# Down sums, rank copies and state sums moved by one tick in a fused attention, scan and FFN kernel

### What does this kernel compute?

```python
x = _layernorm(x + attn(x))            # linear attention, the kernel's first phase
x = _layernorm(x + ffn0(x))            # silu(x W1) * (x W3), Hadamard, W2
x = _layernorm(x + scan(x))            # selective scan, below
x = _layernorm(x + ffn1(x))            # silu(gate) * up, w_down

deltaBC = x @ W_bc.T                   # rank (64), B (32) and C (32) parts
delta = softplus(rank @ W_dt.T + b_dt)
h = exp(delta_t * A) * h + (delta_t * x_t) * B_t     # for every token, 512 features x 32 states
y_t = sum over states of h * C_t ;  result y + x * D
```

### What was edited?

The VectorE add of a down product (`ADD_AT`) goes one tick behind the product's last piece, except for the two units whose down products stand alone; the norms' squares, sums and scalings behind it move with it, and four norms scale two slices a tick in place of one. ScalarE copies the rank product one tick behind it for all tiles but the first, and TensorE waits for each slice of x by itself ahead of its part of the rank product. `LAG` goes from 5 to 4, so that TensorE's state sum of four steps stands one tick sooner, and `leave`, VectorE's taking of a finished `scan_y`, stands at step 5 of the next output (two ticks behind its last sum, two ahead of the next output's first) in place of step 7.

```diff
--- before.py
+++ after.py
@@ -850,13 +850,14 @@
     if u_ <= LAST_UNIT:
         for i_, pos_ in enumerate(pos for pos in range(PIECES) if pos not in down_at_):
             put(t_ + pos_, "gate_up", u_, i_)
-ADD_AT = {tick: key for key, tick in DOWN_END.items()}
+ADD_TICK = {key: tick + (key[0] + 1 not in ALONE) for key, tick in DOWN_END.items()}
+ADD_AT = {tick: key for key, tick in ADD_TICK.items()}
 
 
 NORM_TILE = (2, 3, 0, 1, 0, 2, 3, 1, 0, 2, 1, 3, 2, 3)
 NORM_SCRATCH = (1, 1, 0, 1, 1, 0, 1, 1, 0, 0, 1, 1, 0, 0)
 PASSES_BEFORE_NORM = (0, 0, 1, 2, 2, 3, 4, 4, 5, 5, 6, 6, 7, 7)
-NORM_WIDE = (2, 2, 2, 1, 1, 1, 1, 1, 1, 1, 1, 2, 2, 2)
+NORM_WIDE = (2, 2, 2, 2, 1, 2, 2, 1, 1, 1, 1, 2, 2, 2)
 NORM_BEFORE_FFN = (None, None, 0, 1, 4, 7, 9, 11)
 NORM_AFTER_SCAN = NORM_BEFORE_FFN[NT:]
 NORM_BEFORE_SCAN = (2, 3, 5, 6)
@@ -866,8 +867,8 @@
 PASS_BEFORE = {e: p for es, first in ((NORM_BEFORE_SCAN, 0), (NORM_AT_END, NT)) for p, e in enumerate(es, first)}
 MEAN_PARTS_TICK = {0: 9, 1: 16, 4: 269, 7: 449, 9: 537, 11: 662}
 MEAN_TICK = {0: 9, 1: 16, 4: 273, 7: 453, 9: 541, 11: 662}
-VAR_PARTS_TICK = (12, 19, 105, 209, 281, 305, 401, 461, 497, 549, 593, 665, 689, 777)
-VAR_TICK = (12, 19, 105, 211, 283, 307, 403, 465, 499, 551, 595, 665, 691, 777)
+VAR_PARTS_TICK = (12, 19, 105, 210, 281, 306, 402, 461, 498, 549, 594, 665, 690, 777)
+VAR_TICK = (12, 19, 105, 212, 283, 308, 404, 465, 500, 551, 596, 665, 692, 777)
 SPLIT_TICK = (FIRST_TICK, 36, 163, 282, 374, 469, 556, 667)
 RANK_TICK = (108, 216, 312, 408)
 DT_TICK = ((110, 116, 118, 120), (221, 225, 229, 233), (317, 321, 325, 329), (413, 417, 421, 425))
@@ -898,7 +899,7 @@
 CENTRE_AT, SQUARE_AT, SCALE_AT, FIRST_SQUARE = {}, {}, {}, {}
 for e_, w_ in enumerate(NORM_WIDE):
     if e_ in ZERO_MEAN:
-        squares_ = [DOWN_END[PASS_BEFORE[e_] * UNITS + UNITS - 1, k] + 1 for k in range(KD)]
+        squares_ = [ADD_TICK[PASS_BEFORE[e_] * UNITS + UNITS - 1, k] + 1 for k in range(KD)]
     else:
         squares_ = stretch(MEAN_TICK[e_] + 3 - w_ + (w_ == 1), w_)
         for k_, tick_ in enumerate(stretch(MEAN_TICK[e_] + 1, w_)):
@@ -911,6 +912,7 @@
 SCALE_TICK_END = {e: VAR_TICK[e] + 1 + (KD - 1) // w for e, w in enumerate(NORM_WIDE)}
 SPLIT_AT = {b_ + k_: (p_, k_) for p_, b_ in enumerate(SPLIT_TICK) if p_ for k_ in range(KD)}
 RANK_AT = at_tick(RANK_TICK)
+RANK_COPY_AT = {tick + (t > 0): t for t, tick in enumerate(RANK_TICK)}
 DT_AT = at_tick_by_m(DT_TICK)
 STATES_AT = at_tick_by_m(STATES_TICK)
 SIZE_AT, INPUT_AT, HIGH_AT, DELTA_STORE_AT, REST_AT, MID_AT, LOW_AT, PARTS_STORE_AT = (
@@ -1010,7 +1012,7 @@
     w2x = nc.dram_tensor("w2_split", (2, UNITS, KD, P, HC, 2, P), F32, kind="Internal").ap()
     parts_d = nc.dram_tensor("delta_x_parts", (NO, P, 3, TT), BF16, kind="Internal").ap()
     delta_d = nc.dram_tensor("delta", (NO, QB * QD, JB, TT), F32, kind="Internal").ap()
-    ND, NU, NB, NH, NC_, NR, LAG = 2, 2, 2, 6, 7, 6, 5
+    ND, NU, NB, NH, NC_, NR, LAG = 2, 2, 2, 6, 7, 6, 4
     W13, RH = 2, 6
     with ExitStack() as ctx:
         p = Prog(nc, ctx)
@@ -1333,8 +1335,8 @@
                     if half == 0:
                         pe.wait_ge(s_const, 112)
                         pe.wait_ge(s_bank[0], TURN["rank", t])
-                        pe.wait_ge(s_x, KD * NORM_BEFORE_SCAN[t] + KD)
                     for k in range(2 * half, 2 * half + 2):
+                        pe.wait_ge(s_x, KD * NORM_BEFORE_SCAN[t] + k + 1)
                         mm = pe.matmul(bank[:, :], wall[:, k, :], x[:, k, tok(t)], start=(k == 0), stop=(k == KD - 1))
                     if half:
                         mm.then_inc(s_rm, 1)
@@ -1580,8 +1582,8 @@
                         var_parts(VAR_PARTS_AT[tick])
                     if tick in VAR_AT:
                         inverse_root(VAR_AT[tick])
-                    if tick in RANK_AT:
-                        rank_copy(RANK_AT[tick])
+                    if tick in RANK_COPY_AT:
+                        rank_copy(RANK_COPY_AT[tick])
                     if tick in STATES_AT:
                         states_copy(*STATES_AT[tick])
                     if tick in DT_AT:
@@ -1722,7 +1724,7 @@
                         hidden(HIDDEN_AT[tick])
                     if tick in ADD_AT:
                         add(*ADD_AT[tick])
-                    if SPO <= s < STEPS and s % SPO == 7 or s == STEPS + 5:
+                    if SPO <= s < STEPS and s % SPO == LAG + 1 or s == STEPS + LAG:
                         leave(s // SPO - 1)
                     for e, k in CENTRE_AT.get(tick, ()):
                         centre(e, k)
```

### Where does the old version spend its time?

How to read it: one execution, slowest core, us unless ns; L and a number is a source line. 1 busy time by engine, 2 the same in 40 slices (tenths; PEclk the granted TensorE clock), 3 DMA queues, 4 the chain that set the end, 5 groups by cost and what they waited for, 6 DMA issues and landing times. The chain is left out here.

```text
span 1965.8 us, 27715 instructions
## 1 busy us (share of the span) xinstructions
PE 1795.6 (91%) x9472; PEld 1148.9 (58%) x9472; DVE 1339.4 (68%) x1665; ACT 989.5 (50%) x1671; POOL 1281.8 (65%) x987
## 2 busy tenths in 40 slices
PE   7898898689989999888899899989999999999998
PEld 5566665457755555444555555555555555556886
DVE  2524324332229889779988998789999999994322
ACT  5344242565455556455656555565665556443212
POOL 4534541146427999679987998779888798893111
PEclk9999999899988999999999999999999999999999
DMA  6432422558847778668776877568778677874652
GB/s 235 140 124 92 136 80 76 183 192 284 294 155 261 276 256 281 211 203 282 254 249 226 283 259 255 200 211 289 225 259 293 228 258 258 282 266 140 209 193 98
DMA packets 159292, 427.37 MB, mean 217 GB/s; under 512 B 30992, under 2 KB 54160, under 8 KB 158768
## 3 DMA queue, kind: packets, MB, share of 16 engines
q1 hardware_dynamic: 159152, 425.60, 63.9%
HBM read 356.34 MB, written 69.21 MB: 216 GB/s over the span
## 5 line engine op out<-in xcount | busy, mean ns | idle before, releaser
L1794 POOL TENSOR_TENSOR h_times_c<-h_states,c_rep 128x512 f32<-128x512 f32 x512 | 667.7, 1320 | 163.7 <-PE scan_y L1393 137.5
L1551 ACT ACTIVATE decay<-delta_on_states,a_neg 128x512 f32<-128x512 f32 x512 | 353.8, 693 | 381.4 <-DVE h_states L1697 365.2
L1760 POOL TENSOR_TENSOR h_lo<-silu_in_h_lo,h_hi 128x512 fp32r<-128x512 f32 x128 | 168.0, 1313 | 200.6 <-ACT h_hi L1461 200.3
L1677 DVE TENSOR_TENSOR d_b<-du_spread,b_rep 128x512 f32<-128x512 f32 x384 | 255.9, 666 | 19.1 <-PE du_spread L1384 18.7
L84 PE MATMUL gate<-x_hi,w 128*128 128x512 f32 x512 | 247.5, 483 | 14.8 <-DVE w L1629 6.9
L1697 DVE TENSOR_TENSOR_SCAN h_states<-decay,h_last,d_b 128x512 f32<-128x512 f32 x192 | 245.4, 1278 | 8.8 <-ACT decay L1551 2.2
L1384 PE MATMUL du_spread<-stack,selectors 96*128 96x512 bf16 x512 | 202.7, 396 | 47.7 <-DVE d_b L1677 26.9
L1697 DVE TENSOR_TENSOR_SCAN h_states<-decay,d_b 128x512 f32<-128x512 f32 x192 | 233.8, 1218 | 17.6 <-ACT decay L1551 11.4
L84 PE MATMUL up<-x_hi,w 128*128 128x512 f32 x512 | 243.7, 476 | 1.4 <-DVE silu_in_h_lo L1640 1.4
L84 PE MATMUL y_or_aux<-h_hi,w 128*128 128x512 f32 x468 | 224.3, 479 | 15.9 <-POOL h_lo L1760 15.9
L85 PE MATMUL gate<-x_lo,w 128*128 128x512 f32 x512 | 205.0, 400 | 0.0
(11 more groups left out here) (221 smaller groups left out, 3173.6 us busy)
## 6 DMA issues: line engine op xcount, KB each, us to landing
w<-w_split SPq DMA_DIRECT2D x336, 512.0 KB, 4.2
delta_on_states<-delta SPq DMA_DIRECT2D x256, 512.0 KB, 5.4
w_split<-w_presplit_hi_lo SPq DMA_DIRECT2D x32, 512.0 KB, 3.2
w_split<-w SPq DMA_DIRECT2D x16, 1024.0 KB, 7.3
w_presplit_hi_lo<-in_w13b SPq DMA_DIRECT2D x32, 256.0 KB, 3.6
h_times_c<-in_w13a SPq DMA_DIRECT2D x16, 512.0 KB, 4.2
w_split<-w_presplit SPq DMA_DIRECT2D x16, 512.0 KB, 4.9
delta_x_parts<-delta_x_parts_out SPq DMA_DIRECT2D x16, 384.0 KB, 4.6
```

What stands on the lines that cost most here:

```text
L1551: act.activation(da[:, s % ND], dring[:, s % NR], ACT.Exp, scale=a[:, column(s):column(s) + 1]).then_inc(s_da, 1)
L1677: dve.tensor_tensor(db[:, by_dve(s) % NB], uu[:, i % NU], brep[:, tile_of(s // SPO) % 2], ALU.mult).then_inc(s_db, 1)
L1760: pool.tensor_tensor(hl[:, idx % RH], sg[:, idx % RH], hh[:, idx % RH].bitcast(F32), ALU.subtract).then_inc(s_hl, 1)
L1794: pool.tensor_tensor(hc[:, s % NC_], hs[:, s % NH], crep[:, tile_of(s // SPO) % 2], ALU.mult).then_inc(s_hc, 1)
```

### How long did it take before?

| | before |
|---|---|
| median of three runs | 1960.93 us (1959.46 to 1962.69) |
| profiled execution: its own time / its span | 1967.63 us / 1965.8 us |
| mean granted TensorE clock | 0.974 |
| PE busy | 1795.6 us (91%) |
| DVE (VectorE) busy | 1339.4 us (68%) |
| POOL (GpSimd) busy | 1281.8 us (65%) |
| ACT (ScalarE) busy | 989.5 us (50%) |

### What happened to the run time?

Faster: a run takes 1.6% less time than it did.

| | before | changed |
|---|---|---|
| median | 1960.45 us (6 runs, 1954.47 to 1964.46) | 1930.74 us (6 runs, 1926.98 to 1931.71) |
| profiled execution: its own time / its span | 1967.63 us / 1965.8 us | 1931.71 us / 1929.9 us |
| mean granted TensorE clock of that execution | 0.974 | 0.982 |

The ratio is 0.9844, with a 95% interval from 0.9826 to 0.9863: about 30 us faster. In the two profiled executions, 35.9 us apart, the first state scan starts at 591.0 and 586.5 us and VectorE takes the last state sum at 1786.1 and 1748.6 us. So 4.5 us were won ahead of the scan stretch, 33.0 in it, and 1.6 lost behind it.

A forecast was written before the change was run, and what follows sets the result against it. TensorE and VectorE were taken to bound the scan stretch together. Gains of 35 us, less 6 us at the shared bank and a few us kept by VectorE, made a net 26 us, or 1935 us, between 1911 and 1956.

The forecast's parts named there:

- What bounds the stretch: Scan stretch: TensorE (185.09 of 200 us busy) and VectorE (182.16) set the pace together; some 80 us of waiting left to win.
- The later adds: VectorE's adds in the scan stretch: a tick later, they return about 15 us of TensorE's 26.9 us wait for B's product.
- The rank product: Ahead of the rank product: scaling two slices a tick and waiting slice by slice takes about 5 of 10.5 us.
- The taking of the sum: Leaving `scan_y` two ticks ahead of the next output's first sum takes away say 9 of TensorE's 11.8 us there.
- GpSimd's ring: GpSimd's seven full buffers: a sooner sum ends most of its 134.5 us wait; perhaps 6 us come back to TensorE.
- The cost of the later adds: Shared bank freed later: twelve step-size products two ticks behind a down product meet it, perhaps 0.5 us each, 6 us.
- The feared case: Late adds hold bank 0 against the next down product, about 50 of 84 adds: 64 us lost, about 1990; slower: 0.10.

### Why the time was forecast well though its parts were not

**The outcome.** The forecast was 1935 us between 1911 and 1956; measured were 1930.74. Two causes of about equal size carry the gain. One is that TensorE now waits for each slice of x by itself in front of the rank product, where it had waited for all four: that edit alone gave 15.4 us (1946.14 against 1961.56), and without it and the late rank copy the changed kernel took 1943.06 us, 12.3 more. The other is the sooner state sums, which alone gave 14.5 us (1944.83 against 1959.35), and without which the changed kernel took 1945.01 us, 14.3 more. The adds a tick later, which the forecast named first, gave 3.6 us alone (1956.03 against 1959.58). The total came out near by luck: one term was three times too small and another four times too large, and their errors cancelled.

**What bounds the stretch, forecast as TensorE and VectorE together: right.** In the 200 us read, before and after, both are busy for over nine tenths of the time, and each waits for the other. 33.0 of the 35.9 us between the two profiled executions were won between the first scan and the last taking of a sum.

**The later adds, forecast at 15 us of TensorE's wait: the step that failed.** It was argued that VectorE's 36.8 us of standing in front of the adds delay its product with B, for which TensorE waits 26.9 us, so that ending the one gives back much of the other. With the adds late and nothing else changed VectorE's wait in front of them did fall to 4.7 us. But it stood instead in front of the silu (23.6 to 31.4 us) and of the product with B (18.7 to 25.6), and TensorE's wait for that product only fell to 20.1. About half of what VectorE had waited for an add it now waited for its next operands. And the late adds held TensorE up at the shared bank for 5.4 us, where it had been 0.2. All of TensorE's named waits from 580 to 1760 us went from 88.7 us to 82.1, and 5.1 of these 6.6 us are the wait for the scaling ahead of the rank product, since the norms scale two slices a tick there (10.5 to 5.4). With the other parts present the adds show no clear gain: sooner sums and adds together (1943.06) are 1.8 us below the sums alone (1944.83), and rank edits and adds together won 14.3 us where the rank edits alone won 16.8; neither difference is clear of the noise. Sums and rank edits without the adds were not run, so whether the adds still help in the whole change stays open.

**The rank product, forecast at 5 of 10.5 us: mis-sized, by three.** The mechanism was right: TensorE did not need all four slices to start. Two things were left out. The 10.5 us were read from 580 us on and so covered three of the four rank products; the first, at 546 us, had a wait of 3.25 us of its own. Over all four the wait fell from 13.8 to 3.0 us with the wait per slice, 10.8 less. And each standing still was followed by a slower clock: in the profiled execution before, the mean granted clock was 0.62 from 545 to 554 us, 0.69 from 791 to 802, 0.81 from 1024 to 1033 and 0.76 from 1247 to 1254. The rank products alone took 22.1 us there and 15.7 with the wait per slice, 6.4 less; the FFN products between them were slow too and come on top. 10.8 and 6.4 make 17.2 of the 20.6 us between the two profiled executions (1967.63 and 1947.05). The medians are 15.4 us apart, since the kernel before was profiled in an execution 6 us longer than that median.

**ScalarE's copy a tick later: worth nothing alone.** It halved ScalarE's waiting for the rank product (22.3 to 11.1 us) and left the time at 1961.49 against 1961.56. So ScalarE's standing there cost no time of its own: with the wait per slice alone, and the copy where it was, 15.4 us were won. Whether the late copy adds something beside the wait per slice (16.8 won by both, 15.4 by the one) is within the noise.

**The taking of the sum, forecast at 9, and GpSimd's ring, forecast at 6: right as a sum, shared out wrongly.** Together they gave 14.5 us alone. With only the taking moved to two ticks ahead of the next sum its wait of 11.8 us vanished but 4.8 us were won; the other 10 come with the sum standing a tick sooner. By the waits this is so because GpSimd finds a free buffer (its wait for sums fell from 134.5 to 24.6 us) and delivers low parts and products sooner (TensorE's waits for these from 35.7 to 14.6).

**The cost of the later adds, forecast at 6 for twelve step-size products: the place was right, the items were not.** Behind the adds TensorE waits for the shared bank for 11.2 us in the changed kernel, against 0.2 before. Only 2.9 of these, at three products, are for the step sizes. 6.5 are for the norms' sums (3.7 and 2.8), which the forecast did not price, and 1.8 for down products. The feared case, adds that hold up the next down product at about 50 of their turns, did not come: that wait is the 1.8 us, six times.

**The parts and the whole.** Adds 3.6, rank edits 16.8 and sums 14.5 make 34.9; the change gave 29.7. With intervals of some 4 us to either side of each part, this difference of 5.2 is not clear of the noise. The traces do show something that would cost it: the bank waits above, and TensorE's wait for the product with B, 32.3 us after and 26.9 before.

### What carries over to other kernels?

Price a wait of TensorE by its single pieces, not by its total: of four stops of 2.3 to 4.4 us, 13.8 in all, waiting per slice took away 10.8 us of standing still and 6.4 more in slower products behind them, and behind the pieces of 1.4, 1.0 and 0.5 us that were left the clock stayed up. Where a product takes several slices of an operand, let it wait for each slice; one moved line alone gave 15.4 us here, where the whole change gave 29.7. And before counting the idle time of a busy engine as a gain, ask what it would wait for next: with 32.1 us of waiting taken away at one place, VectorE found 15 of them at two others, and the kernel was 3.6 us faster.

### What did the runs show of the hardware?

**The clock behind a wait.** Behind 4.39 us without a product the granted clock was 0.50 from 792 to 796 us, which is the lower of its two levels, 1.2 against 2.4 GHz; the starts of consecutive FFN products were 0.43 us apart there (796.03 and 796.46) and 0.23 at full clock (784.75 and 784.98). This follows the Trainium skill, "TensorE: Matmul & The Clock Gate", Part 1, by which a gate passes half or all of the clock's pulses, set by how busy TensorE has been. The traces differ in what follows a shorter stop in front of a rank product, whose halves take 1.9 us each at full clock. Behind 3.25 us before the first half took 3.75 us; behind 3.23 us in the kernel with only the taking moved it took 1.96. Behind 2.26 us before it took 2.44, and behind the same 2.26 us with only the copy late 1.95. Behind the stops of 1.42 us and less that the wait per slice leaves, no half took over 2.2 us, those that were cut in pieces included. Executions with a lower mean clock are mostly the longer ones: twelve with the late adds alone went from 1947.47 us at 0.982 to 1962.15 at 0.974. The stops at the rank products are not the only source of this: the six runs of the changed kernel, whose trace has just one of 1.42 us, lie within 4.7 us, but the six with the wait per slice alone go from 1942.10 us at 0.983 to 1951.84 at 0.977.

**The scaling beside GpSimd.** Part of why slices of x came late: the same VectorE multiplication took 0.68 us at 791.23, when GpSimd stood still, and 1.39 us at 788.20, beside a GpSimd multiplication. The Trainium skill, "SBUF — State Buffer", "Who interferes with whom", says that a VectorE instruction with two inputs in SBUF contends with a GpSimd instruction that reads SBUF; the trace agrees. Where a scaling and a GpSimd multiplication began together, at 1018.56 us, it was GpSimd that lost: 0.66 us against 1.81, in place of its 1.28. Products with B, one of whose inputs is in PSUM, kept to 0.66 to 0.70 us in all 384 cases. This is not the whole reason: ahead of the first rank product GpSimd stood still, the four scalings took 2.49 us together, and TensorE still waited 3.25 us. What that scaling beside GpSimd costs the kernel was not measured by a run.
